# Attention in a five-stage kernel: loops written out, scores and mask on 64-row tiles, keys turned by DMA

### What is the reference?

```python
def _L0_attn_ref(x, Wk, Wq, Wv, Wo, bo, kln_w, kln_b, qln_w, qln_b):
    b, t, e = x.shape                # 8, 512, 128
    h = HEADS                        # 16
    s = e // h                       # 8
    scale = 1.0 / math.sqrt(s)
    k = (x @ Wk).reshape(b, t, h, s)
    q = (x @ Wq).reshape(b, t, h, s)
    v = (x @ Wv).reshape(b, t, h, s)
    k = _layernorm(k, kln_w, kln_b)
    q = _layernorm(q, qln_w, qln_b)
    dot = jnp.einsum('bqhs,bkhs->bhqk', q, k) * scale
    causal = jnp.tril(jnp.ones((t, t), dtype=bool))
    dot = jnp.where(causal, dot, -jnp.inf)
    attn = jax.nn.softmax(dot, axis=-1)
    out = jnp.einsum('bhqk,bkhs->bqhs', attn, v).reshape(b, t, e)
    return out @ Wo + bo
```

### What does the change do?

Three things are changed together. Every engine's loops over rounds and experts are written out, so that waits and addresses are constants. The keys are turned by four DMA transposes a group, from the split keys straight to the turned buffer, in place of eight TensorE transposes, a ScalarE copy and two spreading DMAs; the padded buffer and its zeroing are gone. The scores of the two heads of a tile are matmuls of 64 rows each, one on rows 0 to 63 and one on rows 64 to 127; the mask is added in two halves per head, each contracted over 64 rows, with a second matrix that swaps the halves.

```diff
-            with sp.Fori(0, B // 2 - 1) as it:
-                spread_keys(it, False)
+            for it in range(B // 2 - 1):
+                turn_keys(it, False)
...
-                    sp.wait_ge(B_me, B_ROUNDS.passed("misc", it, item in EARLY, kind, g, 0))
-                    for r in range(2):
-                        rows = slice(QL * r, QL * r + QL)
-                        sp.dma_start(kp[rows, g % NG, :, r, :], kt_[rows, g % 2]).then_inc(B_kp[g % NG], 16)
+                    ahead = item in EARLY
+                    if g % NG == 0:
+                        sp.wait_ge(B_ks, it * 2 + (2 * ahead + g // NG + 1))
+                    sp.wait_ge(B_s2, B_ROUNDS.passed("k", it, ahead, "k", g - NG, 7))
+                    for t in range(NT):
+                        c0 = (g % NG) * 2 * P
+                        sp.dma_start_transpose(kt_[:, g % NG, t], ks[:, g // NG, t, c0:c0 + 2 * P]).then_inc(B_kt[g % NG], 16)
...
+            lower, upper = slice(0, QL), slice(QL, P)
+            own.link(g.memset(swapped[:], 0.0))
+            own.link(g.tensor_copy(mask_q[upper, lower], mask_q[upper, upper]))
+            own.link(g.memset(mask_q[upper, upper], NEG))
+            own.link(g.tensor_copy(swapped[upper, lower], identb[upper, upper]))
+            own.link(g.tensor_copy(swapped[lower, upper], identb[lower, lower]))
...
                     for h in range(2):
-                        dst = banks2[ring][:, h, 0:(qt + 1) * P]
-                        t_.matmul(dst, qt1[:, g % 2, hp, qt * P:(qt + 1) * P], kp[:, g % NG, hp, h, 0:(qt + 1) * P],
-                                  start=True, stop=False)
-                        ins = t_.matmul(banks2[ring][:, h, qt * P:(qt + 1) * P], identb[:], mask_q[:],
-                                        start=False, stop=True)
+                        t_.matmul(banks2[ring][:, h, 0:(qt + 1) * P], qt1[HALF[h], g % 2, hp, qt * P:(qt + 1) * P],
+                                  kt_[HALF[h], g % NG, 0:qt + 1, hp, :], start=True, stop=False)
+                    for half in range(2):
+                        for h in range(2):
+                            picks = (identb if half == h else swapped)[HALF[h], :]
+                            ins = t_.matmul(banks2[ring][:, h, qt * P + half * QL:(qt + 1) * P], picks,
+                                            mask_q[HALF[h], 0:P - half * QL], start=False, stop=(half == 1))
...
                     for h in range(2):
-                        dst = banks2[ring][:, h, 0:T - kt * P]
-                        ins = t_.matmul(dst, kp[:, g % NG, hp, h, kt * P:(kt + 1) * P], qt2[:, g % 2, hp, kt * P:T],
-                                        start=True, stop=True)
+                        ins = t_.matmul(banks2[ring][:, h, 0:T - kt * P], kt_[HALF[h], g % NG, kt, hp, :],
+                                        qt2[HALF[h], g % 2, hp, kt * P:T], start=True, stop=True)
```

More of the change, by code:

```diff
@@ L37, in __init__ @@
     def __init__(self, eng, sem):
[L38 to L46, removed]
+        self.eng, self.sem, self.n = eng, sem, 0
     def link(self, ins):
@@ L51, in link @@
         ins.then_inc(self.sem, 1)
-        self.eng.wait_ge(self.sem, self.it * self.per + (self.start + self.n))
+        self.eng.wait_ge(self.sem, self.n)
 def at(half, par, per, n):
@@ L67 @@
 QL = 64
+HALF = (slice(0, QL), slice(QL, P))
+LAST_ROUND = B // 2 - 1
 class Rounds:
@@ L87, in place @@
         names = self.streams[stream]
-        if isinstance(it, int) and it >= 0:
+        if it == LAST_ROUND:
             names = [x for x in names if x not in self.early]
@@ L181 @@
     "m": lambda x: x[0] == "m", "pv": lambda x: x[0] == "pv", "ot": lambda x: x[0] == "pv" and x[2] == NT - 1,
-    "rows": lambda x: x[0] == "q" and x[2] == 7, "misc": lambda x: x[0] in "KQZOAW",
+    "rows": lambda x: x[0] == "q" and x[2] == 7, "misc": lambda x: x[0] in "QZOAW",
     "K0": lambda x: x[0] == "K" and x[1] % NG == 0, "K1": lambda x: x[0] == "K" and x[1] % NG == 1,
@@ L468, in build @@
         mask_q = Bm("mask_q", [P, P], BF16)
+        swapped = Bm("swapped", [P, P], BF16)
         lnw, lnb = Bm("lnw", [P, 2, D]), Bm("lnb", [P, 2, D])
@@ L473, in build @@
         vp = Bm("vp", [P, 2, NT, H * SL])
-        kp = Bm("kp", [P, NG, 2, 2, T], BF16)
-        kt_ = Bm("kt", [P, 2, 2, T], BF16)
+        kt_ = Bm("kt", [P, NG, NT, 2, P], BF16)
         qt1, qt2 = Bm("qt1", [P, 2, 2, T], BF16), Bm("qt2", [P, 2, 2, T], BF16)
@@ L482, in build @@
         aT = Bm("aT", [P, T])
-        B_in, B_const, B_kz = sem("B_ln_in"), sem("B_constants"), sem("B_kp_zero")
+        B_in, B_const = sem("B_ln_in"), sem("B_constants")
         B_ks, B_qs, B_v, B_bo = sem("B_k_split"), sem("B_q_split"), sem("B_v_padded"), sem("B_bo_added")
         B_mf, B_me = sem("B_misc_full"), sem("B_misc_empty")
-        B_kp = [sem(f"B_kp{i}") for i in range(NG)]
+        B_kt = [sem(f"B_keys_turned{i}") for i in range(NG)]
         B_s1, B_mx, B_m = sem("B_scores_q"), sem("B_max"), sem("B_max_in_q")
@@ L625, in store_comb @@
                                  comb[:, par, :, :].rearrange("p m n -> p (m n)")).then_inc(C_cw[par], 16)
-            with sp.Fori(0, B // 2 - 1) as hb:
+            for hb in range(B // 2 - 1):
                 store_comb(hb)
             store_comb(B // 2 - 1)
-            with sp.Fori(1, EXP // 2) as pr:
+            for pr in range(1, EXP // 2):
                 for par in range(2):
@@ L643, in _, with turn_keys @@
                 stage_comb(b)
[L644 to L648, removed]
+            key_skips = [Skip(B_ROUNDS, sp, B_kt[g], f"K{g}", 16 * NT) for g in range(NG)]
+            def turn_keys(it, first, last=False):
                 for item in b_items(first, last):
@@ L654, in spread_keys @@
                         continue
-                    sp.wait_ge(B_me, B_ROUNDS.passed("misc", it, item in EARLY, kind, g, 0))
-                    for r in range(2):
-                        rows = slice(QL * r, QL * r + QL)
-                        sp.dma_start(kp[rows, g % NG, :, r, :], kt_[rows, g % 2]).then_inc(B_kp[g % NG], 16)
-                    if first:
-                        skips[g % NG].after(item)
-            spread_keys(-1, True)
-            with sp.Fori(0, B // 2 - 1) as it:
-                spread_keys(it, False)
-            spread_keys(B // 2 - 1, False, True)
-            for g in range(NG):
-                sp.wait_ge(B_kp[g], 32 * (2 * (B // 2 + 2) - 1))
+                    ahead = item in EARLY
[5 more added lines that the diff above has]
+                        sp.dma_start_transpose(kt_[:, g % NG, t], ks[:, g // NG, t, c0:c0 + 2 * P]).then_inc(B_kt[g % NG], 16)
+                    if first:
+                        key_skips[g % NG].after(item)
+            turn_keys(-1, True)
+            for it in range(B // 2 - 1):
+                turn_keys(it, False)
+            turn_keys(B // 2 - 1, False, True)
             sp.sem_inc(B_end, 1)
@@ L801, in normed @@
                     if step == 0:
-                        pool.wait_ge(B_mf, B_ROUNDS.passed("misc", it, ahead, "KZ"[1 - n], NG * b + NG - 1 - PG, 0))
+                        if n == 1:
+                            for i in range(NG):
+                                pool.wait_ge(B_kt[i], 16 * NT * B_ROUNDS.passed(f"K{i}", it, ahead, "K", NG * b + i - PG, 0))
+                        else:
+                            pool.wait_ge(B_mf, B_ROUNDS.passed("misc", it, ahead, "Z", NG * b + NG - 1 - PG, 0))
                         pool.sem_inc(turns, 1)
@@ L832, in pool_round @@
                         continue
-                    if first and kind == "nb":
-                        pool.wait_ge(C_hp, NJ * EXP)
-                        g.memset(kp[:], 0.0).then_inc(B_kz, 1)
                     if kind == "m":
@@ L859, in _ @@
             pool_round(-1, True)
-            with pool.Fori(0, B // 2 - 1) as it:
-                own.loop(it, 2 * 2 * 6)
+            for it in range(B // 2 - 1):
                 pool_round(it, False)
-            own.end_loop(B // 2 - 1)
             pool_round(B // 2 - 1, False, True)
@@ L1112, in _ @@
             dve_round_c(-1, True)
-            with dve.Fori(0, B // 2 - 1) as it:
-                own.loop(it, 2 * (1 + 1 + 2))
+            for it in range(B // 2 - 1):
                 dve_round_c(it, False)
-            own.end_loop(B // 2 - 1)
             dve_round_c(B // 2 - 1, False, True)
@@ L1125, in _ @@
             dve.sem_inc(C_pp, 2)
-            with dve.Fori(0, EXP // 2) as pr:
+            for pr in range(EXP // 2):
                 for par in range(2):
@@ L1231, in _ @@
             dve_round(-1, True)
-            with dve.Fori(0, B // 2 - 1) as it:
-                own.loop(it, PG * 3 + 2 * 4)
+            for it in range(B // 2 - 1):
                 dve_round(it, False)
-            own.end_loop(B // 2 - 1)
             dve_round(B // 2 - 1, False, True)
@@ L1519, in _ @@
             dve_round_g(-1, True)
-            with dve.Fori(0, EXP // 2 - 1) as it:
```

(46 more changed lines are left out.)

### What did one profiled run look like?

The page is one execution under the profiler, slowest core; times in us unless marked ns, Lnnn a source line. Parts: engine busy times, 40 slices in busy tenths (PEclk is TensorE's granted clock), DMA queues, the critical chain, the costliest instruction groups (busy, mean ns, idle before and its releaser), DMA issues.

```text
span 1086.1 us, 20632 instructions
## 1 busy us (share of the span) xinstructions
PE 919.8 (85%) x6577; PEld 615.8 (57%) x6614; DVE 712.3 (66%) x1512; ACT 625.7 (58%) x1129; POOL 569.8 (52%) x645
## 2 busy tenths in 40 slices
PE   7688879988999899899999868677788886999980
PEld 4366654477555555555555446454555655998870
DVE  6788852125777677677766565999857673646374
ACT  6466664421887687678778746344478664333320
POOL 3400019261675566656642217999306771888772
PEclk9899989999999999999999969879989998999995
DMA  5011111434010010100101049900011102223277
GB/s 144 1 78 78 77 79 58 135 128 135 21 31 21 22 30 21 31 21 21 30 21 30 2 79 149 298 11 0 1 39 43 51 28 79 83 78 92 73 204 219
DMA packets 83841, 74.46 MB, mean 69 GB/s; under 512 B 6786, under 2 KB 76876, under 8 KB 81712
## 3 DMA queue, kind: packets, MB, share of 16 engines
q1 hardware_dynamic: 73392, 64.03, 22.3%
q0 software_dynamic: 4608, 6.64, 1.9%
q10 hardware_dynamic: 5760, 2.70, 0.9%
HBM read 34.14 MB, written 33.70 MB: 62 GB/s over the span
## 4 chain that ended last, share of the span: by engine, by line
PE 32%; DVE 18%; POOL 10%; issue 9%; ACT 2%; DMA 1%; ACTq 0%; DVEq 0%; POOLq 0%
PE banks L2030 6%; PE banks L2002 5%; PE banks L2016 5%; POOL y_dram L975 4%; PE banks L2056 3%; DVE B_mneg L1150 2%; PE banks L2004 2%; DVE D_dmx L1282 2%; PE banks L2114 2%; PE banks L2069 2%; PE banks L2165 1%; DVE banks L1331 1%; DVE D_sc L1308 1%; POOL x L951 1%; DVE D_pr L1293 1%
## 5 line engine op out<-in xcount | busy, mean ns | idle before, releaser
L1150 DVE TENSOR_REDUCE B_mneg<-banks 128x2 f32<-128x256 f32 (+3 forms) x256 | 208.5, 824 | 76.9 <-PE banks L2004 68.3
L1669 ACT ACTIVATE B_pt<-banks 128x1024 f32<-128x1024 f32 (+3 forms) x256 | 178.7, 708 | 72.9 <-PE banks L2016 67.8
L792 POOL TENSOR_SCALAR_AFFINE_SELECT B_pt<-B_pt 128x512 f32<-128x512 f32 x128 | 81.2, 634 | 170.4 <-ACT B_pt L1669 161.3
L2002 PE MATMUL banks<-B_kp,B_qt 128*128 128x128 bf16 (+3 forms) x507 | 124.7, 299 | 1.8 <-DVE B_mneg L1150 0.6
L2016 PE MATMUL banks<-B_qt,B_kp 128*128 128x256 bf16 (+3 forms) x480 | 105.2, 297 | 12.1 <-issue 5.2
L2004 PE MATMUL banks<-B_mask_q,B_identb 128*128 128x128 bf16 x512 | 101.8, 219 | 0.7 <-issue 0.6
L2030 PE MATMUL banks<-B_pt,B_vp 128*32 128x512 f32 (+3 forms) x1024 | 95.5, 445 | 1.4 <-ACT B_ot L1675 0.7
L1819 ACT ACTIVATE F_gh<-banks 128x512 f32<-128x512 f32 (+1 forms) x96 | 50.0, 526 | 78.8 <-PE banks L2234 74.2
L930 POOL DMA_INDIRECT rows_dram<-F_xs,F_rowi x64 | 62.4, 975 | 60.2 <-issue 59.6
L2165 PE MATMUL banks<-D_qk 128*128 128x512 f32 x128 | 74.9, 671 | 10.2 <-DVE D_pr L1293 10.2
L975 POOL DMA_INDIRECT y_dram<-F_yo,F_ide x60 | 60.8, 1014 | 37.8 <-DVE F_yo L1510 17.4
(11 more groups left out here) (292 smaller groups left out, 2192.3 us busy)
## 6 DMA issues: line engine op xcount, KB each, us to landing
comb_dram<-C_comb SPq DMA_DIRECT2D x8, 1024.0 KB, 3.9
C_cst<-comb_dram SPq DMA_DIRECT2D x8, 1024.0 KB, 4.8
B_kp<-B_kt SPq DMA_DIRECT2D x64, 128.0 KB, 2.4
rows_dram<-D_zeros SPq DMA_DIRECT2D x8, 650.0 KB, 17.8
F_xe<-rows_dram SPq DMA_DIRECT2D x8, 650.0 KB, 3.9
C_w<-w_in SPq DMA_DIRECT2D x16, 256.0 KB, 2.9
y_dram<-D_zeros SPq DMA_DIRECT2D x2, 2048.0 KB, 19.0
F_gw<-mw_in SPq DMA_DIRECT2D x16, 256.0 KB, 3.0
```

The lines of the kernel that those rows point to most:

```text
L792: g.affine_select(out=w, in_=w, compare_op=ALU.is_ge, fill=0.0, base=0, pattern=[[0, G], [1, P]], channel_multiplier=-1).then_inc(B_md, 1)
L1150: v.tensor_reduce(mneg[:, g % 2, qt, 2 * hp:2 * hp + 2], banks2[pair_of_banks(item)][:, :, 0:(qt + 1) * P], X, ALU.max, negate=True).then_ ...
L1669: a.activation(pt[:, 2 * hp:2 * hp + 2, PT_AT[kt]:PT_AT[kt] + w], banks2[pair_of_banks(item)][:, :, 0:w], ACT.Exp).then_inc(B_ex, 1)
L2002: t_.matmul(dst, qt1[:, g % 2, hp, qt * P:(qt + 1) * P], kp[:, g % NG, hp, h, 0:(qt + 1) * P], start=True, stop=False)
```

### How long did it take before?

| | |
|---|---|
| time, median of 3 (lowest to highest) | 1091.5 us (1090.92 to 1092.26) |
| span of the profiled execution | 1086.1 us |
| busy PE, PEld, DVE, ACT, POOL | 919.8, 615.8, 712.3, 625.7, 569.8 us |
| chain that ended last: PE, DVE, POOL, issue | 32%, 18%, 10%, 9% |
| mean granted TensorE clock | 0.945 |

### Faster or slower?

Faster: a run takes 4.6% less time than it did.

| | before | after |
|---|---|---|
| time, median of 5 (lowest to highest) | 1091.06 us (1088.66 to 1092.26) | 1041.65 us (1036.81 to 1042.0) |
| span of the profiled execution | 1086.1 us | 1035.1 us |
| busy PE, PEld, DVE | 919.8, 615.8, 712.3 us | 857.0, 557.6, 708.6 us |
| busy ACT, POOL | 625.7, 569.8 us | 583.8, 563.6 us |
| chain that ended last: PE, DVE, POOL, ACT, issue | 32%, 18%, 10%, 2%, 9% | 20%, 22%, 14%, 5%, 11% |

The ratio is 0.9538, with a 95% interval of 0.9518 to 0.9557: 49.4 us less, where 69 had been forecast. The profiled execution of the changed kernel took 1036.81 us and is the fastest of its five, so a few us between its profile and another's say little.

What follows compares the result with a forecast made beforehand. TensorE was taken to bound the attention, busy 227.7 of 240 us. 55 us from the groups and about 15 us from the loops sum to 70 us, giving 1022 us, range 970 to 1090 us.

Steps and rivals of the forecast that it cites:

- Two halves at once: Attention scores by query and key take about 4.3 us a group; the 64-row halves side by side save half, 2.1 us.
- The mask: In attention scores, 32 mask matmuls replace 16 at 0.06 us; paired they cost about as much, unpaired up to 1 us more.
- The written-out loops: Whole program: removing jumps at some eight places, 2.49 us of issue at one in attention, and register arithmetic gives about 15 us.
- The transposes by DMA: Attention keys: four a group on one queue, issued more than a group ahead; up to about 2 us each stays hidden.
- The way to the other side: Key transposes take 3 us each one after the other, 12 us a group, become the bound; kernel ends near 1140 us.
- The group: Attention on four heads, repeating about every 10.5 us, 32 times: loses 1.7 us each, 55 us in all, after some waiting.
- the engines' own needs: Attention, per group: TensorE needs some 7.5 to 9 us, VectorE and ScalarE roughly 8 us, ScalarE after losing a key copy.

### Why was the prediction right in direction and range, and what it mis-sized?

The main cause of the measured 49.4 us is that the scores of two heads run side by side on the two 64-row halves of TensorE. With the loops written out alone the kernel took 1075.2 us against 1090.5 us before; with the 64-row tiles added, and the keys still turned by TensorE and ScalarE, 1044.2 us; with the DMA transposes too, 1041.7 us. So 31 us come from the tiles, 15 us from the loops, and 2.5 us, within the spread of the runs, from the transposes by DMA. The tiles also make the spreading copies of the keys needless, but with the loops alone written out the trace lists nobody as waiting for those copies.

- Two halves at once: said to halve 4.3 us of scores a group. Right. Two heads' 512-column scores hold the chain 0.23 us, where one head held it 0.22 us, and 78 such matmuls of 381 ns each fill only 15.0 us, where 81 of 382 ns filled 26.7 us before. The mask was said to cost about as much as before, and four of its matmuls on the two halves take 0.09 us, against two of 0.06 us.
- The written-out loops: said to bring 15 us. Measured alone, 15.2 us (ratio 0.9856, 0.9826 to 0.9887). The profiles put 6.2 us between the first and the last group's result, where the chain of the kernel before shows two jumps between rounds, 2.70 and 2.49 us of issue (time in which the engine waited for nothing that the profile shows). They put 5.1 us before the first group's result, and leave some 4 us without a place. That the sum came out right is in part luck: it counted some eight such jumps in the whole program, and the profiles show the two in the attention and no gain behind it (456.6 us to the end before, 456.8 us with the loops written out). The Trainium skill, page "Runtime: NRT & Kernel Launch", section "Instruction fetch mechanics", says that a taken branch outside the instructions already fetched stalls until they arrive; the two gaps at the rounds' ends agree with it, but no run here separates fetching from the registers' arithmetic.
- The transposes by DMA: said to stay hidden up to about 2 us each. Right. Each holds SyncE's queue 1.25 us and lands in 2.4 us, four a group take 5.0 us of a group's 9.9 us, and no engine is listed as waiting for them. What they take off TensorE (0.45 us a group) and ScalarE (1.0 us) brought 0.02 us a group. The way to the other side, one after the other at 3 us, did not come.
- The group: said to lose 1.7 us, 55 us in 32 groups. This is the term that was mis-sized. From 10.90 us with the loops alone it fell to 9.87 us, 1.03 us, and all but 0.02 us of that was there before the DMA transposes. Loops alone to the changed kernel are 34 us, not 55.
- Why less: the engines' own needs were forecast well, TensorE at 7.5 to 9 us a group and VectorE and ScalarE at some 8; measured, they are busy 8.9, 8.0 and 7.6 us of a group. (For ScalarE 8 was a little high: 184.9 of 240 us busy are 8.1 us in a group of 10.5, and from that the key copy of 1.0 us was still to go.) What was put too low is the waiting that comes on top: a group takes 9.87 us, about 1 us more than its busiest engine works. No single lightening removed it. Taking the mask's matmuls away (23 us of TensorE by the chain) left the time at 1041.7 us. Halving VectorE's row maxima (97 us less) gave 1036.7 us and halving GpSimd's norm steps (57 us less) 1035.0 us, both with intervals that overlap the changed kernel's; all three together gave 1027.7 us with still 9.54 us a group. The key copies taken from ScalarE, 22 us between 330 and 560 us, turned into idle time. So did the key transposes taken from TensorE, although with them left on TensorE they stand in the chain of waits (0.55 us).
- With those three lightened the chain shows a loop of 9.01 us, five times between 431 and 487 us: transposed queries, exponentials and copies on ScalarE, weighted values, the result turned through PSUM bank 6, the division, and the next transposes through the same bank. TensorE has 2.7 us of it, ScalarE 3.6, and 1.9 us is issue. That this fixed order of the items is also what holds the changed kernel is argued from that chain and from the small gains, not shown: in the changed kernel's own chain VectorE, TensorE, ScalarE and GpSimd take turns (between 330 and 560 us VectorE's row maxima lead with 14.8%, TensorE's value weighting has 12.3%, ScalarE's exponentials 6.0%, one norm step of GpSimd 4.4%), and no run changed the order.

### What carries over to other kernels?

Where a head fills only 64 rows of a contraction, try two heads on the two row halves of TensorE, each writing to its own PSUM bank, rather than padding each with zeros to 128 rows: here two heads' scores then took 0.23 us of the chain, where one had taken 0.22 us. When the busiest engine is relieved, do not size the gain by the busy time of the next engine alone: here that promised 1.7 us a group and 1.03 us came. The time round the loop of waits that the engines' fixed lists make looks like the better measure, but no run here tested it. A piece of work in the chain of waits is worth its length only where nothing else stands right behind it: about 1.4 us of transposes and copies taken from TensorE and ScalarE in each of 32 groups brought 0.02 us a group.

### What did the runs show of the hardware that was not expected?

- A DMA transpose of 128 rows by 256 bf16 columns within SBUF held the issuing queue 1.25 us and landed in 2.4 us, the same 2.4 us as a spreading copy of the kernel before.
- Where the loops over rounds turned in the attention, the chain had 2.49 and 2.70 us of issue on TensorE; writing out the loops of the whole program took off 15 us.
- Weight loads of 64 rows were hardly shorter in the records than those of 128: 95 ns for the mask's, against 98 ns in the kernel before. Even so, four mask matmuls, each with a load of its own, passed in 0.09 us of the chain.
